# Edges grouped in blocks of 128 with a tile each, and their sums dealt singly over the turn

## The chip, the core and the metric

One core of a Trainium2 chip runs the kernel. The metric is the device time of one launch in microseconds, as the median of several runs. TensorE multiplies matrices (clock 2.4 GHz when granted in full), VectorE, ScalarE and POOL (GpSimd) work element by element, SyncE (SP) and POOL issue transfers. Each engine has its own queue and works it off in order; they wait for each other by semaphores.

## The reference

6250 nodes with rows x of 512 values and 100,000 edges (src, dst), sorted by nothing that the kernel may rely on, go through three parts:

```python
edge_index = jnp.stack([src, dst])
xn = _layernorm(x, axis=-1)
x = x + gnn(xn, edge_index) + mix(xn)          # then ffn(x)
# gnn: h = relu(xn @ W1 + b1) @ W2 + b2 ; h + segment_sum(h[dst], src)
# mix: layer norm, k, q, v, attention by exponential features of k and q,
#      projection, then layer norm, gelu MLP, both with residual
# ffn: layer norm, pairwise means of the row (haar), interpolation, fc1, gelu, fc2, back, residual
```

The change touches only the sum over edges: each node's row gets the sum of the hidden rows (256 values of relu(xn @ W1 + b1)) of its edges' far ends, and the count of its edges for the bias. W2 is applied after the sum.

## The kernel before, in words

The 6250 nodes are 50 tiles of 125 rows; a step is two tiles, 25 steps to a pass. The sums live in SBUF as `ACC`, 257 words for each tile (`RW`), the last being the edge count.

**First pass** (up to about 470 us): keys and norms of every step, the hidden rows, written to the DRAM tensor `hidden_rows` as pairs of 16-bit halves; beside it VectorE sorts the edges by tile (lines 1329 to 1356), and from turn `SORTED` on `rank_part` and TensorE's `sort_part` list the groups: which tile each belongs to (`pair_off`, the offset into `ACC`), which rows are to be gathered (`row_of`) and which of the 125 rows of its tile each edge adds to (`lane_of`).

**A pair** is a group of 256 edges, two blocks of 128, that all add to one tile. There are E // 256 + NT = 440 pairs, 50 of them for the remainders at the tiles' ends. For pair n, POOL issues two gathers of 128 rows into a ring of 12 pairs (line 583; `RING`), VectorE makes one-hot tables of 128 x 125 for both blocks, eight tables in one instruction for four pairs (line 1591), TensorE multiplies table and rows, four products that accumulate in one bank (`groups`, lines 810 to 813), and VectorE adds the bank to the tile's sums (line 1609). The banks alternate between BE and BH, so pair n waits for the add of pair n - 2 (`pe.wait_ge(g_add, n)`). The tile's offset is known only at run time: for every four pairs VectorE's sequencer loads four offsets into registers (line 1601), and each add also waits for the one before it (line 1607).

**Order of the work around it.** Nothing schedules at run time: the pairs are dealt over the turns by `pair_counts` and, in a turn, over fixed places by `spread`. 8 pairs stand ahead of the second pass, 8 in each of its 25 turns, 8 behind it; the third pass has 8 in each turn. A step's rows may be finished only when its sums are complete, so the last stages of a step (W2, layer norm, fc1, fc2: lines 950 to 1004 on TensorE, `add_b2`, `x1_rows`, `ll_rows`, `out_rows` on VectorE) lag `LAG` = 23 turns behind. After the third pass's 25 turns come 23 turns that hold only these last stages, the tail, and 6 of them have 4 pairs each.

In a turn of the **second pass** TensorE does: value products of the first tile (line 835 and two more), pair 0, those of the second tile, pair 1, the next step's q product (698), pair 2, its fold (685), pair 3, transposes (853), q product, pair 4, fold, pair 5, output products (865), pair 6, output products, pair 7. VectorE does: sums of the exponentials (1683 to 1692), scaled rows (1696), adds of pairs 0 to 4 with a one-hot table behind every fourth, low halves of x (1386), squares and folds of the next step (1510, 1502), the add of pair 5, the output rows (1710) of the first tile, pair 6, of the second, pair 7, statistics (1634 to 1640).

In a turn of the **third pass** TensorE does features (917), 2 pairs, features, 2 pairs, second MLP product (926), 2 pairs, second MLP product, transposes (904), 2 pairs; VectorE: skip rows (1737, 1739), adds, rows of the MLP (1747), adds. ScalarE does exponentials, gelus and copies out of PSUM. SP loads x_t, x, y_rows and z_rows and stores results.

## Time and profile before

| | |
|---|---|
| median of 3 runs | 1844.07 us (1843.81 to 1848.31) |
| the profiled execution, its own time | 1847.16 us |
| its span, first to last instruction | 1845.3 us |
| granted TensorE clock, mean | 0.957 |
| TensorE busy | 1658.0 us (90%) |
| VectorE busy | 1188.5 us (64%) |
| POOL busy | 1062.9 us (58%) |
| ScalarE busy | 430.1 us (23%) |
| chain that ended last | PE 39%, DVE 20%, DMA 16%, POOL 15%, issue 8% |
| first pass | up to about 470 us |
| second pass | about 480 to 1045 us |
| third pass | about 1061 to 1610 us |
| tail | to 1845 us |

PE is TensorE, DVE VectorE, ACT ScalarE. A busy share is one over stages with different limits, so each stage is read by itself. "Issue" is time in which an engine waited for nothing that the profile shows. `DVEq` is VectorE's sequencer: it loads registers and waits, and the engine behind it may still be at work. Line numbers are those of the kernel before.

### The profile page before, as it was taken

To read this page: it belongs to the slowest core of one execution; us is meant where nothing else is said; L and a number is where in the kernel's file an instruction comes from. 1 tells how busy PE (TensorE), PEld (TensorE's weight loads), DVE (VectorE), ACT (ScalarE), POOL (GpSimd) and SP (SyncE) were. 2 spreads that over 40 slices of the span, in tenths; PEclk is the share of its full clock that TensorE was granted. 3 is DMA by queue.
4 is the path that set the end of the run, shared out by engine and by line. 5 is a ranking of instruction groups with operands and counts; after the bars stand their busy time and mean duration, and the time that the engine had idled before them with its cause. 6 is when DMAs were issued, how large, how long until landed. Compare 5 with 4: busy or idle time off the path is not lost.

```text
span 1845.3 us, 23861 instructions
## 1 busy us (share of the span) xinstructions
PE 1658.0 (90%) x8107; PEld 1233.6 (67%) x8107; DVE 1188.5 (64%) x2470; ACT 430.1 (23%) x880; POOL 1062.9 (58%) x1101
## 2 busy tenths in 40 slices
PE   5998998899898999999999699899998998879996
PEld 3777777677677787787777466666666665645443
DVE  6799999885355667667666444344444445669886
ACT  2243444344101111111111122111221111123332
POOL 3023333333577677777777777777777777752000
PEclk8998999999899999999999799999999999989998
DMA  6023222222346555565565655556555655443332
GB/s 185 14 82 107 81 87 84 76 78 77 109 139 191 163 179 172 172 187 173 168 186 156 200 172 174 169 176 174 172 174 171 176 179 174 148 139 128 117 119 86
DMA packets 87389, 263.51 MB, mean 143 GB/s; under 512 B 18751, under 2 KB 20799, under 8 KB 87270
## 3 DMA queue, kind: packets, MB, share of 16 engines
q0 software_dynamic: 43456, 119.44, 23.3%
q1 hardware_dynamic: 43814, 142.56, 22.6%
q8 instruction: 66, 1.08, 0.2%
q14 instruction: 53, 0.43, 0.1%
HBM read 217.13 MB, written 44.80 MB: 142 GB/s over the span
## 4 chain that ended last, share of the span: by engine, by line
PE 39%; DVE 20%; DMA 16%; POOL 15%; issue 8%; ACT 1%; DVEq 0%; SPq 0%; POOLq 0%; ACTq 0%
POOL sb_weights L583 14%; DVE sb_weights L1329 7%; DMA sb_weights<-hidden_rows,sb_weights 6%; PE bank L926 4%; PE bank L917 3%; DMA sb_step<-z_rows 3%; DMA sb_step<-x_t 3%; PE bank L865 3%; DMA sb_weights<-z_rows 3%; PE bank L835 2%; PE bank L836 2%; PE bank L837 2%; DVE sb_step L1510 2%; PE bank L685 1%; PE bank L686 1%
## 5 line engine op out<-in xcount | busy, mean ns | idle before, releaser
L583 POOL DMA_INDIRECT sb_weights<-hidden_rows,sb_weights x880 | 898.6, 1021 | 279.6 <-issue 243.9
L1609 DVE TENSOR_TENSOR sb_acc<-sb_acc,bank 125x257 f32 x220 | 92.5, 420 | 240.9 <-PE bank L813 187.9
L926 PE MATMUL bank<-sb_weights,sb_step 128*125 128x512 f32 x400 | 190.8, 622 | 0.7 <-ACT sb_weights L1266 0.7
L917 PE MATMUL bank<-sb_weights,sb_step 128*128 128x250 f32 x800 | 185.5, 385 | 5.7 <-issue 3.0
L1329 DVE TENSOR_TENSOR sb_weights<-sb_weights 128x512 f32<-128x512 f32 x256 | 172.5, 715 | 3.6
L917 PEld LDWEIGHTS bank<-sb_weights,sb_step 128*128 128x128 f32 x800 | 151.8, 195 | 28.9 <-issue 11.0
L1609 DVE TENSOR_TENSOR sb_acc<-sb_acc,turn_bank 125x257 f32 x220 | 92.5, 420 | 120.6 <-PE turn_bank L813 98.3
L550 POOL TENSOR_SCALAR sb_const<-sb_const 125x2 f32<-125x2 f32 x25 | 9.4, 376 | 273.4 <-ACT sb_step L1091 273.4
L685 PE MATMUL bank<-sb_w_parts,sb_x_high 128*125 128x512 f32 (+1 forms) x400 | 140.3, 351 | 0.0
L698 PE MATMUL bank<-sb_w_parts,sb_x_high 128*125 128x256 f32 (+1 forms) x300 | 105.4, 351 | 35.0 <-DVE sb_step L1510 32.2
L686 PE MATMUL bank<-sb_w_parts,sb_x_high 128*125 128x512 f32 (+1 forms) x400 | 136.0, 340 | 0.0
L687 PE MATMUL bank<-sb_w_parts,sb_x_low 128*125 128x512 f32 (+1 forms) x400 | 135.6, 339 | 0.0
L1591 DVE TENSOR_TENSOR sb_weights<-sb_const,sb_weights 128x1000 f16<-128x1000 f16 x110 | 131.4, 1195 | 0.0
L1107 ACT ACTIVATE sb_step<-sb_step 125x256 f32<-125x256 f32 x100 | 50.8, 508 | 337.5 <-DVE sb_step L1502 337.5
L926 PEld LDWEIGHTS bank<-sb_weights,sb_step 128*125 128x125 f32 x400 | 75.4, 198 | 80.8 <-issue 79.6
L810 PE MATMUL turn_bank<-sb_weights 128*125 128x257 f16 x220 | 64.1, 292 | 54.0 <-DMA sb_weights<-hidden_rows,sb_weights 44.5
L592 POOL TENSOR_TENSOR sb_step<-sb_step,sb_const 125x2 f32<-125x2 f32 x25 | 19.3, 770 | 160.6 <-DVE sb_step L1778 160.5
L700 PE MATMUL bank<-sb_w_parts,sb_x_low 128*125 128x256 f32 (+1 forms) x300 | 97.0, 323 | 0.0
L699 PE MATMUL bank<-sb_w_parts,sb_x_high 128*125 128x256 f32 (+1 forms) x300 | 96.8, 323 | 0.0
L865 PE MATMUL bank<-sb_const,sb_step 128*125 128x512 f32 x200 | 94.6, 595 | 0.0
L810 PE MATMUL bank<-sb_weights 128*125 128x257 f16 x220 | 62.4, 284 | 34.8 <-DVE sb_acc L1609 22.0
L1386 DVE TENSOR_TENSOR sb_x_low<-sb_step,sb_x_high 128x1000 fp32r<-128x1000 f32 x50 | 65.2, 1305 | 42.8 <-ACT sb_x_high L1117 42.2
(296 smaller groups left out, 3542.7 us busy)
## 6 DMA issues: line engine op xcount, KB each, us to landing
sb_step<-x SPq DMA_DIRECT2D x63, 500.0 KB
sb_step<-x_t SPq DMA_DIRECT2D x50, 500.0 KB, 7.2
sb_weights<-hidden_rows,sb_weights POOLq DMA_INDIRECT x880, 4.5
y_rows<-sb_step SPq DMA_DIRECT2D x25, 500.0 KB
sb_step<-y_rows SPq DMA_DIRECT2D x25, 500.0 KB
z_rows<-sb_step SPq DMA_DIRECT2D x25, 500.0 KB
sb_weights<-z_rows SPq DMA_DIRECT2D x13, 500.0 KB
out<-sb_weights SPq DMA_DIRECT2D x13, 500.0 KB
```

Of the source, the lines that this page charges most:

```text
L583: pool.indirect_dma_start(out=ring[:, n % RING * 2 + h, 0:HID], out_offset=None, in_=table, in_offset=bass.IndirectOffsetOnAxis(ap=row_of[ ...
L685: pe.matmul(bk, high, rhs(0, c), start=c == 0, stop=False)
L686: pe.matmul(bk, high, rhs(1, c), start=False, stop=False)
L687: mm = pe.matmul(bk, low, rhs(0, c), start=False, stop=c == KC - 1)
L698: pe.matmul(outs[c], high, first, start=c == 0, stop=False)
L810: pe.matmul(bk[0:P, 0:RW], one_hot, row[:, LOW_AND_ONE], start=True, stop=False)
L865: mm = pe.matmul(banks[m][0:P, :], qpT[:, c, m * P:(m + 1) * P], pmat[:, c, :], start=False, stop=c == KH - 1)
L917: last = pe.matmul(bk[:, (c % 2) * 250:(c % 2) * 250 + 2 * P], mlp1_w[:, k, c * 128:(c + 1) * 128], hT3[:, t.s, k, :], start=k == 0, stop= ...
L926: mm = pe.matmul((BC, BD)[m][0:P, :], gT3[:, k, m * P:(m + 1) * P], mlp2_w[:, k, :], start=k == 0, stop=k == KC - 1)
L1329: sort_op(dve.tensor_tensor(half(target, c, lo), a, b, op))
L1591: dve.tensor_tensor(hit[q % 2], iota_h.unsqueeze(1).to_broadcast([128, 2 * BP, P]), lane_of.rearrange("p n h -> p (n h)")[:, q * 2 * BP:(q ...
L1609: dve.tensor_tensor(dst, dst, (BE, BH)[n % 2][0:P, 0:RW], ALU.add).then_inc(g_add, 1)
```

## The change

- A group is now one block of 128 edges with a tile of its own: 781 + 50 = 831 groups, taken as 416 pairs, 832 gathers instead of 880. The two groups of a pair may belong to different tiles.
- Each group accumulates in one bank, two products instead of four; the first group of every pair is in BE, the second in BH. TensorE waits for the add of the group that last used the bank: the corresponding one of the pair before.
- VectorE adds each group: 832 adds instead of 440. Offsets are loaded for four groups at a time: 208 loads instead of 110.
- The one-hot tables of four pairs are eight instructions of 128 x 125 with the lane as a scalar of each row.
- `pair_counts` gives 8 pairs to every turn of the third pass and none to the tail. In the third pass the 8 places of a turn have one pair each; four of them are in the middle of the features and the second MLP products.
- In the listing of the first pass the edges' ends are cut into two 16-bit parts each, the picks are 16 in two rounds of eight, the products run on 16-bit operands.

```diff
-PAIRS = E // 256 + NT
+BLOCKS = E // 128
+GROUPS = BLOCKS + NT
+PAIRS = (GROUPS + 1) // 2
...
-        third.append(min(8 if len(third) < STEPS else 4, PAIRS - start - sum(third)))
+        third.append(min(8, PAIRS - start - sum(third)))
...
-                        pool.wait_ge(g_mm, n - RING + 2)
+                        pool.wait_ge(g_mm, 2 * (n - RING) + 3)
...
-                    if n >= 2:
-                        pe.wait_ge(g_add, n)
                     for h in (0, 1):
-                        bk, one_hot, row = (BE, BH)[n % 2], hit[n // BP % 2][:, n % BP * 2 + h, :], ring_h[:, n % RING * 2 + h]
-                        if h == 0:
-                            pe.matmul(bk[0:P, 0:RW], one_hot, row[:, LOW_AND_ONE], start=True, stop=False)
-                        mm = pe.matmul(bk[0:P, 0:HID], one_hot, row[:, HIGH], start=False, stop=False)
-                        if h == 1:
-                            mm = pe.matmul(bk[0:P, 0:RW], one_hot, row[:, LOW_AND_ONE], start=False, stop=True)
-                    mm.then_inc(g_mm, 1)
+                        if n > 0:
+                            pe.wait_ge(g_add, 2 * n + h)
+                        bk, one_hot, row = (BE, BH)[h], hit[n // BP % 2][:, n % BP * 2 + h, :], ring_h[:, n % RING * 2 + h]
+                        pe.matmul(bk[0:P, 0:RW], one_hot, row[:, LOW_AND_ONE], start=True, stop=False)
+                        pe.matmul(bk[0:P, 0:HID], one_hot, row[:, HIGH], start=False, stop=True).then_inc(g_mm, 1)
...
+                    if c == 2 * i:
+                        groups(between)
...
+                    if m == 0:
+                        groups(between)
...
-                counts = spread(THIRD[v], 4)
+                counts = spread(THIRD[v], 8)
...
-                    features(steps[a], 0)
-                    groups(counts[0])
+                    features(steps[a], 0, counts[0])
+                    groups(counts[1])
...
-                    mlp2(steps[a], 1)
+                    mlp2(steps[a], 1, counts[6])
...
-                    for q in range(4):
-                        mm = dve.tensor_scalar(pick[:, q, :], pair_at, part4[:, q:q + 1], None, ALU.is_equal)
...
+            def blocks_picked(i, done):
+
+                for q in range(8):
+                    mm = dve.tensor_scalar(pick[:, q, :], pair_at[:, i * PAIRS:(i + 1) * PAIRS], part8[:, q:q + 1], None, ALU.is_equal)
...
-                dve.tensor_tensor(hit[q % 2], iota_h.unsqueeze(1).to_broadcast([128, 2 * BP, P]),
-                                  lane_of.rearrange("p n h -> p (n h)")[:, q * 2 * BP:(q + 1) * 2 * BP].unsqueeze(2).to_broadcast(
-                                      [128, 2 * BP, P]), ALU.is_equal).then_inc(hits, 1)
+                for k in range(2 * BP):
+                    g = 2 * BP * q + k
+                    mm = dve.tensor_scalar(hit[q % 2][:, k, :], iota_h[:, :], lane_of[g // PAIRS][:, g % PAIRS:g % PAIRS + 1], None,
+                                           ALU.is_equal)
+                mm.then_inc(hits, 1)
...
-                for n in range(added[0], added[0] + count):
-                    if n % BP == 0:
+                for i in range(2 * added[0], 2 * (added[0] + count)):
+                    if i % BP == 0:
...
-                    dve.wait_ge(g_mm, n + 2)
-                    if n > 0:
-                        dve.wait_ge(g_add, n + 1)
-                    dst = ACC[0:P, bass.ds(offs[n], RW)]
-                    dve.tensor_tensor(dst, dst, (BE, BH)[n % 2][0:P, 0:RW], ALU.add).then_inc(g_add, 1)
-                    if n % BP == BP - 1 and n // BP + 2 < BATCHES:
-                        one_hots(n // BP + 2)
+                    dve.wait_ge(g_mm, i + 2)
+                    if i > 0:
+                        dve.wait_ge(g_add, i + 1)
+                    dst = ACC[0:P, bass.ds(offs[i], RW)]
+                    dve.tensor_tensor(dst, dst, (BE, BH)[i % 2][0:P, 0:RW], ALU.add).then_inc(g_add, 1)
+                    if i % (2 * BP) == 2 * BP - 1 and i // (2 * BP) + 2 < BATCHES:
+                        one_hots(i // (2 * BP) + 2)
...
                     skip_rows(steps[a])
+                    add_groups(counts[0])
                     if 0 <= b + 1:
                         x1_rows(steps[b + 1])
-                    add_groups(counts[0] + counts[1])
+                    add_groups(sum(counts[1:5]))
                     if 0 <= b:
                         out_rows(steps[b])
                     if 0 <= b + 1:
                         ll_rows(steps[b + 1])
-                    add_groups(counts[2])
+                    add_groups(sum(counts[5:7]))
                     z_rows(steps[a])
-                    add_groups(counts[3])
+                    add_groups(counts[7])
```

## Rows read from the trace of the kernel before

**Rows 1.** Page, costliest groups: count | busy us, mean ns | idle before
```profile
L583 POOL DMA_INDIRECT sb_weights<-hidden_rows,sb_weights x880 | 898.6, 1021 | 279.6 <-issue 243.9
...
L1609 DVE TENSOR_TENSOR sb_acc<-sb_acc,bank 125x257 f32 x220 | 92.5, 420 | 240.9 <-PE bank L813 187.9
...
L1609 DVE TENSOR_TENSOR sb_acc<-sb_acc,turn_bank 125x257 f32 x220 | 92.5, 420 | 120.6 <-PE turn_bank L813 98.3
...
L1591 DVE TENSOR_TENSOR sb_weights<-sb_const,sb_weights 128x1000 f16<-128x1000 f16 x110 | 131.4, 1195 | 0.0
```

**Rows 2.** Windows in the second and the third pass
```profile
core 0: us, PE busy (x) PEld busy (x) DVE busy (x) ACT busy (x) POOL busy (x), PEclk, DMA share, GB/s
740.00:840.00 100.00, 99.72 (x585) 79.31 (x584) 67.94 (x174) 13.10 (x20) 77.15 (x76) 1.00 0.59 177
1300.00:1400.00 100.00, 92.02 (x416) 63.26 (x415) 41.68 (x65) 19.32 (x38) 76.83 (x77) 0.97 0.59 176
```

**Rows 3.** Timeline of VectorE over one turn of the second pass
```profile
723.94 0.42 DVE L1609 TENSOR_TENSOR sb_acc<-sb_acc,bank 125x257 f32 x1 [1.74 <-issue]
...
724.56 0.42 DVE L1609 TENSOR_TENSOR sb_acc<-sb_acc,turn_bank 125x257 f32 x1 [0.20 <-DVE sb_acc L1609]
...
730.84 1.20 DVE L1386 TENSOR_TENSOR sb_x_low<-sb_step,sb_x_high 128x1000 fp32r<-128x1000 f32 x1 [0.67 <-ACT sb_x_high L1117]
...
732.63 0.48 DVE L1502 SCALAR_TENSOR_TENSOR sb_step<-bank,sb_const 125x256 f32<-125x256 f32 x1
...
735.41 0.75 DVE L1710 SCALAR_TENSOR_TENSOR sb_step<-bank,sb_const 125x512 f32<-125x512 f32 x1
...
737.51 1.28 DVE L1634 BATCH_NORM_STATS2 sb_const<-sb_step 125x6 f32<-125x512 f32 x2
...
743.03 0.42 DVE L1609 TENSOR_TENSOR sb_acc<-sb_acc,bank 125x257 f32 x1 [1.71 <-PE turn_bank L813]
```

**Rows 4.** Timeline of TensorE over the same turn: start us, us, instruction
```profile
722.23 0.27 PE L810 MATMUL turn_bank<-sb_weights 128*125 128x257 f16 x1
...
729.01 0.27 PE L810 MATMUL bank<-sb_weights 128*125 128x257 f16 x1
...
733.46 1.88 PE L865 MATMUL bank<-sb_const,sb_step 128*125 128x512 f32 x4
...
735.17 0.27 PE L810 MATMUL turn_bank<-sb_weights 128*125 128x257 f16 x1
```

**Rows 5.** Lines 1634 and 1737: ns min/median/max, first and last start
```profile
L1634 DVE BATCH_NORM_STATS2 sb_const<-sb_step x50: 665/680/692, 543.4 to 1044.0; 125x6 f32<-125x512 f32 x50
...
L1737 DVE TENSOR_TENSOR sb_step<-sb_step x25: 1210/1218/1265, 1063.2 to 1589.3; 125x1024 f32<-125x1024 f32 x25
```

**Rows 6.** Line 1601, the register load, around 741 and around 746.5 us
```profile
L1601 DVEq TENSOR_LOAD <-sb_const x1: 2168/2168/2168, 740.6 to 740.6; - x1
...
L1601 DVEq TENSOR_LOAD <-sb_const x1: 340/340/340, 746.5 to 746.5; - x1
```

**Rows 7.** Lines 1459 and 1542, instructions of one tensor and a scalar
```profile
L1459 DVE TENSOR_SCALAR sb_weights<-sb_const x4: 221/222/227, 60.1 to 60.5; 128x128 f32<-128x128 f32 x4
...
L1542 DVE TENSOR_SCALAR sb_weights<-sb_weights,sb_const 128x440 f32<-128x440 f32 x4 | 1.5, 446 | 0.0
```

**Rows 8.** Timeline around 1615 us: two gathers and a one-hot instruction
```profile
1612.61 0.95 POOL L583 DMA_INDIRECT sb_weights<-hidden_rows,sb_weights  x1 [0.30 <-issue]
...
1614.92 1.19 DVE L1591 TENSOR_TENSOR sb_weights<-sb_const,sb_weights 128x1000 f16<-128x1000 f16 x1
...
1615.12 1.82 POOL L583 DMA_INDIRECT sb_weights<-hidden_rows,sb_weights  x1 [0.30 <-issue]
```

**Rows 9.** Timeline of VectorE in the tail: line 1806, once a turn
```profile
1639.59 0.42 DVE L1806 SCALAR_TENSOR_TENSOR sb_step<-bank,sb_step 125x256 f32<-125x256 f32 x1
...
1693.96 0.42 DVE L1806 SCALAR_TENSOR_TENSOR sb_step<-bank,sb_step 125x256 f32<-125x256 f32 x1
...
1754.49 0.42 DVE L1806 SCALAR_TENSOR_TENSOR sb_step<-bank,sb_step 125x256 f32<-125x256 f32 x1
```

More of the change, by code:

```diff
@@ L906, in transposes, with features @@
                     last.then_inc(tr, 1)
-            def features(t, i):
+            def features(t, i, between):
                 bk = (BA, BB)[i]
@@ L1048, in _ @@
                         transposes(steps[a + 1])
-                    groups(counts[3])
+                    groups(counts[7])
                     if a + 1 == STEPS:
@@ L1061, in _ @@
                         x1_opened(steps[b + 2], 0)
-                    groups(counts[0])
                     fc1(steps[b])
```

126 lines of the change are left out of this document (65 added, 61 removed).

## The prediction

> **What bounds the kernel now.** I read the profile in this order: the costliest groups, the windows, the timelines of VectorE and TensorE over one turn of the second pass, the rows of a few single lines, and last the tail. The costliest groups [rows 1] show two things. The gathers on POOL cost 898.6 us of work and 243.9 us of issue time between them: (898.6 + 243.9) / 880 = 1.30 us each, so a turn of 8 pairs (16 gathers) asks for 20.8 us of POOL. The adds into the sums are 440 at 0.42 us and the one-hot tables 110 at 1.195 us, both on VectorE.
>
> The windows [rows 2] say which of these counts where. In the second pass (740 to 840 us) TensorE is busy 99.72 of 100 us at full clock, VectorE 67.94, POOL 77.15. In the third (1300 to 1400) TensorE has 92.02, and POOL starts 77 gathers in 100 us, 1.30 us each again: 20.8 us a turn. A turn of the second pass takes 19.1 us in the timeline (723.94 to 743.03 [rows 3]) and 20.8 us on the mean of the pass, (1044.0 - 0.6 - 543.4) / 24 [rows 5]; a turn of the third takes (1589.3 - 1063.2) / 24 = 21.9 us [rows 5], the last three of them being longer. So TensorE sets the pace first, and POOL from the point where the 12 pairs of gathers ahead are used up. VectorE is the bound in neither; its order is what matters here.
>
> **The wait that the change adds.** Before, pair n may be computed when pair n - 2 has been added. After, each group of 128 edges has a bank of its own and TensorE waits for group i - 2: it can be one pair ahead of VectorE, no longer two. In a turn of the second pass, TensorE has pair 0 between the two value products and pair 1 behind the second. VectorE adds pair 0 only behind the statistics and the scaled rows of line 1696. In the rows, pair 1 starts on TensorE at 722.23 [rows 4] and pair 0 is added at 723.94 to 724.36 [rows 3]: harmless before, a stall of 2.1 us after even with nothing else changed. Queued behind that wait on TensorE are the next step's products (lines 698 and 685), and for them wait VectorE's lines 1510 and 1502, behind which stand the last adds and lines 1710 and 1634. That closes a loop, which I now time.
>
> *Leg A, add of group 0 to line 1502.* The add takes 0.42, the semaphore about 0.1 (an estimate: half of the 0.20 that an add waits for the one before it [rows 3]). TensorE then goes from pair 1 to pair 4 in 729.01 - 722.23 = 6.78 us [rows 4], plus 0.4 because the second group of pair 1 waits for the second add, 0.62 us behind the first (724.56 - 723.94) and not 0.22. Pair 4 starts at 7.7, is ready at 8.25, its two adds take 0.62 + 0.33 and end at 9.2; line 1386 and 1510 take 732.63 - 730.84 = 1.79. Together 11.0 us.
>
> *Leg B, line 1502 to line 1634.* Now 737.51 - 732.63 = 4.88 us [rows 3]. After, the adds of pair 5 stand at 1.46 and 2.08, the second ends at 2.50; only then may the second group of pair 6 be computed, so the second output product starts at 2.82 and ends 735.17 - 733.46 = 1.71 later, about 4.6 (733.46 [rows 4]). Its reading (line 1710) starts at 4.7 where it stood at 735.41 - 732.63 = 2.78: 1.92 later. The extra add of pair 7 costs 0.62. Leg B: 7.4 us. The one-hot calls in it are costed below at no change.
>
> *Leg C, line 1634 to the next add of group 0.* 743.03 - 737.51 = 5.52 us [rows 3], unchanged.
>
> The loop is 11.0 + 7.4 + 5.5 = 23.9, say 24.0 us, against 19.1 in these rows.
>
> **Register loads.** Line 1601 loads four offsets per instruction; there are 4 in a turn after, 2 before. One took 340 ns, another in the same place of the order every turn 2168 ns (at 740.6, behind a dense run of short instructions) [rows 6], and the latter is in leg C already. The two new ones stand ahead of pairs 4 and 6. At 340 ns both are hidden (behind the product of pair 4, behind line 1710); at 2168 ns the first delays pair 4's adds by 1.7 us, the second pair 6's reading by 1.1. Both ends: 24.0 and 26.8. They follow one-hot calls and the reads of line 1502, runs that are dense but short, so I take 0.5 of these 2.8: **24.5 us a turn**. If the load in leg C were short too, the loop would be 22.2.
>
> **One-hot calls.** Eight calls of 128x125 in f16 with a per-row scalar replace one 128x1000 instruction (1195 ns [rows 1]). No row has this form. The nearest is the 128x128 instruction of line 1459, whose scalar is a constant: 222 ns, four of them starting at 60.1 to 60.5, 0.14 us apart [rows 7]; 8 x 0.14 = 1.1 us, about the 1.195 us of now. From the other side, 446 ns at 440 elements [rows 7] would be over 3 us a batch if nothing overlapped; I take the near row, nothing saved and nothing lost, with 0.1 to 0.2 a call as its bounds (-0.3 to +0.5 us a batch).
>
> A gather that ran beside the one-hot instruction took 1.82 us (1615.12, the instruction from 1614.92 [rows 8]) where the mean is 1.02 [rows 1]. The Trainium skill, SBUF — State Buffer, section "SBUF: two separate sides", says VectorE instructions in a two-port mode keep GpSimd from writing its descriptors, and counts one-input scalar forms in SBUF among those; by that rule the new calls block as the old one does, and POOL keeps its 1.30 us a gather, against this change. If they don't block, the gathers could fall to 0.95 + 0.30 = 1.25 us [rows 8], 20.0 us a turn, and that is used in the rival below.
>
> **The sum, on the profiled execution (span 1845.3 us, its own time 1847.16, median of the runs 1844.07).**
> - Listing of edges in the first pass: the keys are cut into four f16 parts rather than two, 16 picks rather than 4 (446 ns or less each [rows 7]), more columns. 12 x 0.45 = 5.4 us at most for picks, plus about 3 for the rest, part of it beside TensorE's work: **+5** (0 to 9).
> - The two runs of 4 pairs ahead of the second pass and the 8 behind it: each pair costs 0.62 us more of VectorE in lockstep, but gathers limit them now: **0** (-3 to +5).
> - Second pass: 24 turns x (24.5 - 20.8) = **+88**. The mean of 20.8 holds turns that wait for x_t or gathers; both are hidden in a 24.5 us turn.
> - Third pass: the loop there is short. VectorE does lines 1747, two adds, one-hots, 1737 and 1739 between two turns, some 1.1 + 2 x 1.2 + 0.9 us behind the last adds, and TensorE comes to the second pair of the next turn after some 5 us; I put the wait at 1.6 us (an estimate; 0 to 3) on a turn of about 19 (0.92 x 20.8 [rows 2]): 20.9, just under the 20.8 to 21.2 of the gathers that bind now. With the ring of gathers full after a slow second pass: **-5** (-15 to +15).
> - The last three turns, where lines 1767 to 1798 stand between the adds: a pair in the middle of the features and one in the middle of the second product wait for adds that VectorE makes behind that work, about 4 us a turn: **+11** (+4 to +20).
> - The tail: 6 turns lose 4 pairs each. With pairs the interval of line 1806 is (1693.96 - 1639.59) / 5 = 10.87 us, without (1754.49 - 1693.96) / 7 = 8.65 [rows 9]: 5 x 2.2 = 11 us, and the first turn of the tail, where two adds stand ahead of line 1784, 4 more: **-15** (-10 to -19). What is late next is the load of z_rows, which sets the turns without pairs.
>
> Sum: 5 + 0 + 88 - 5 + 11 - 15 = **+84 us**, 1844 + 84 = **1928 us**. 48 gathers fewer are worth nothing by themselves: they are those of the tail, and the path to the end of the third pass keeps 832.
>
> **The rivals.**
> 1. *Slow loop*: both new loads take 2.2 us, or a one-hot call 0.28 us: 26.8 us a turn, 24 x 2.3 = 55 us more, 1983 us. For it: the 2168 ns row. Against: the 340 ns row, which also stands next to a one-hot. Chance 0.17.
> 2. *Short loop*: all loads take 340 ns, the loop is 22.2, 24 x 2.3 = 55 us less, and 5 less elsewhere: 1868 us. Against: the same place has the long load every turn. Chance 0.13. The Trainium skill, DMA: Bandwidth & Descriptors, "Latency and other measured facts", gives such a load a floor of about 600 ns; by it a turn would be 22.5 and the time near 1880. The 340 ns row is under that floor and the 2168 ns row far above it.
> 3. *Faster*: the loop stays hidden behind the gathers. It decides at 20.8 us a turn: if VectorE's chain is shorter than that, the second pass costs nothing, the gathers at 1.25 instead of 1.30 us give 0.8 us in some 25 turns, 20 us, and the tail 15; less 7 for listing and last turns: about 1816 us. Against: the 2.1 us stall stands in the rows as they are, and three adds come on top. Chance 0.06.
> 4. *No difference*: a loop near 22 whose cost the tail and the full ring give back, or the wait acting on the pair and not the group, so that TensorE stays two pairs ahead: about 1844. Chance 0.04.
>
> **How the numbers follow.** Forecast 0.60, the rivals 0.17, 0.13, 0.06 and 0.04. Range 1868 to 1990: from the short loop to just over the slow one, leaving out the two that end near or below the present time and the outer ends of the small terms. About 0.3%, 5.5 us, is what can be told from no change here. Slower 0.90, same 0.04, faster 0.06.
>
> **What would show it.** In the second pass: intervals of line 1634 of about 24.5 us, TensorE idle 2 to 3 us a turn ahead of pair 1 and 1 to 2 ahead of pair 6, both put down to the adds of line 1609; VectorE nearly without idle time; POOL waiting for TensorE. Intervals of line 1737 near 21; intervals of line 1806 of 8.7 us from the second turn of the tail on. The prediction is wrong if the intervals of line 1634 stay at 20 to 21, or if the stalls appear but some other turn gives the time back.

## The result, and the profile after

The changed kernel takes **1961.13 us** in the median of nine runs (1945.96 to 1967.84), against 1846.53 (1839.19 to 1850.41, ten runs) before: a ratio of **1.0616, 95% interval 1.0588 to 1.0644**. The forecast was 1928 in a range of 1868 to 1990. The profiled execution took 1954.55 us with a span of 1952.4, 107.1 us over the span before.

The costliest groups of the page after, to be read against [rows 1]:

```profile
L585 POOL DMA_INDIRECT sb_weights<-hidden_rows,sb_weights x832 | 826.8, 994 | 384.3 <-issue 211.5
L1621 DVE TENSOR_TENSOR sb_acc<-sb_acc,bank 125x257 f32 x416 | 174.5, 419 | 269.7 <-PE bank L815 212.1
L814 PE MATMUL bank<-sb_weights 128*125 128x257 f16 x416 | 121.5, 292 | 151.8 <-DVE sb_acc L1621 144.2
L1621 DVE TENSOR_TENSOR sb_acc<-sb_acc,turn_bank 125x257 f32 x416 | 175.9, 423 | 86.1 <-DVE sb_acc L1621 80.7
```

The gathers have 104.7 us more idle time than before (384.3 against 279.6) though 48 of them are gone, the adds are 832 of the old length, and TensorE's group products (line 814) stand 144.2 us for the adds of line 1621. Windows in the same places as [rows 2] say where:

```profile
core 0: us, PE busy (x) PEld busy (x) DVE busy (x) ACT busy (x) POOL busy (x), PEclk, DMA share, GB/s
740.00:840.00 100.00, 83.47 (x457) 65.14 (x456) 68.40 (x222) 10.07 (x16) 61.84 (x64) 0.94 0.47 145
1300.00:1400.00 100.00, 93.27 (x441) 64.68 (x440) 64.10 (x181) 20.99 (x40) 76.85 (x77) 1.00 0.61 178
```

In the second pass TensorE falls from 99.72 to 83.47 busy and POOL from 77.15 to 61.84; neither VectorE (68.40) nor any other engine is full. That is a loop of waits. In the third pass TensorE is where it was (93.27 against 92.02), though VectorE does half as much again (64.10 against 41.68). The starts of the two lines that mark the turns, against [rows 5]:

```profile
L1646 DVE BATCH_NORM_STATS2 sb_const<-sb_step x50: 668/678/695, 553.7 to 1166.1; 125x6 f32<-125x512 f32 x50
...
L1749 DVE TENSOR_TENSOR sb_step<-sb_step x25: 1205/1215/1225, 1180.7 to 1701.4; 125x1024 f32<-125x1024 f32 x25
```

The second pass takes (1166.1 - 0.7 - 553.7) / 24 = 25.5 us a turn (20.8 before). One of its turns on VectorE, with the same steps as in [rows 3]:

```profile
833.65 0.68 DVE L1646 BATCH_NORM_STATS2 sb_const<-sb_step 125x6 f32<-125x512 f32 x1
...
836.18 0.62 DVE L1708 TENSOR_SCALAR sb_step<-sb_step 125x256 f32<-125x256 f32 x2
838.83 0.42 DVE L1621 TENSOR_TENSOR sb_acc<-sb_acc,bank 125x257 f32 x1 [2.04 <-issue]
839.46 0.42 DVE L1621 TENSOR_TENSOR sb_acc<-sb_acc,turn_bank 125x257 f32 x1 [0.20 <-DVE sb_acc L1621]
...
850.77 0.48 DVE L1503 SCALAR_TENSOR_TENSOR sb_step<-bank,sb_const 125x256 f32<-125x256 f32 x1
...
858.44 1.28 DVE L1646 BATCH_NORM_STATS2 sb_const<-sb_step 125x6 f32<-125x512 f32 x2
...
864.20 0.42 DVE L1621 TENSOR_TENSOR sb_acc<-sb_acc,bank 125x257 f32 x1 [2.02 <-issue]
```

Leg A is 850.77 - 838.83 = 11.94 (11.0 forecast), leg B 858.44 - 850.77 = 7.67 (7.4), leg C 864.20 - 858.44 = 5.76 (5.5). On TensorE the same turn has the two stalls that the prediction named, ahead of pair 1 and of pair 6. The last column is idle time and what ended it:

```profile
839.40 0.45 PE L814 MATMUL bank<-sb_weights 128*125 128x257 f16 x1 [2.90 <-DVE sb_acc L1621]
...
852.79 0.29 PE L814 MATMUL bank<-sb_weights 128*125 128x257 f16 x1 [1.09 <-DVE sb_acc L1621]
```

The product at 839.40 is 0.45 us long, that at 852.79 is 0.29. The reason is something that the prediction did not have: for 3.4 us from 838.86 on, that is from half a microsecond before the stall ends, TensorE's granted clock is 0.50, that is 1.2 and not 2.4 GHz. Windows over that stretch and the one after it:

```profile
838.86:842.27 3.41, 2.87 (x10) 2.33 (x11) 1.67 (x4) 0.00 (x0) 1.07 (x2) 0.50 0.61 219
842.27:845.68 3.41, 3.41 (x33) 3.41 (x31) 1.13 (x3) 0.00 (x0) 2.31 (x3) 1.00 0.57 178
```

Every turn from 760 us on has such a stretch, most of them one. Before the change only the last of the last 20 turns had one of that length.

Where the 107.1 us lie, from the starts of the marking lines in the traces (us; "rest" is from the last turn of the third pass to the end of the span). The columns e1 to e9 are the runs of the next section:

```
                                before   after    e1      e3      e5      e6      e7      e9
last key sum of the first pass   467.2   469.2   468.1   470.6   467.1   467.9   471.2   468.4
to the first statistics           76.2    84.5    83.0    84.0    76.4    76.4    83.7    80.0
second pass, 24 intervals        500.1   611.8   544.3   519.4   498.0   499.7   505.9   504.3
to the third pass                 19.8    15.2     9.0    15.2    10.0    20.3    15.2    15.2
third pass, 22 intervals         465.8   451.7   458.6   450.4   461.7   467.5   451.1   449.9
its last two                      60.3    69.0    58.7    70.0    54.9    56.2    61.3    59.1
rest                             256.0   251.0   257.3   248.4   257.0   255.7   242.7   243.3
span                            1845.3  1952.4  1879.0  1857.9  1825.0  1843.6  1831.0  1820.2
```

### The profile page after: what moved, and what is told of

It reads as the page before. It is cut to its first block, busy times and chain, and to the rows that moved or that the text cites. A ratio compares the mean times of both kernels' runs of the same rounds, so it can differ in the third digit from the quotient of the medians.

```text
span 1952.4 us, 25696 instructions
## 1 busy us (share of the span) xinstructions
PE 1687.0 (86%) x8052; PEld 1232.4 (63%) x8052; DVE 1376.3 (70%) x3603; ACT 428.9 (22%) x880; POOL 989.0 (51%) x1053
## 3 DMA queue, kind: packets, MB, share of 16 engines
q0 software_dynamic: 41168, 113.34, 20.7%
## 4 chain that ended last, share of the span: by engine, by line
PE 41%; DVE 37%; issue 9%; DMA 8%; POOL 3%; DVEq 2%; ACT 1%; SPq 0%; POOLq 0%; ACTq 0%
PE bank L929 8%; DVE sb_weights L1330 6%; DVE sb_acc L1621 6%; PE bank L918 4%; DVE sb_weights L1603 3%; DVE sb_step L1511 3%; DMA sb_weights<-z_rows 3%; DMA sb_step<-z_rows 3%; PE bank L866 2%; PE turn_bank L814 2%; PE bank L814 2%; POOL sb_weights L585 2%; DVE sb_x_low L1387 2%; PE bank L815 2%; DVE sb_step L1503 2%
## 5 line engine op out<-in xcount | busy, mean ns | idle before, releaser
L585 POOL DMA_INDIRECT sb_weights<-hidden_rows,sb_weights x832 | 826.8, 994 | 384.3 <-issue 211.5
L1621 DVE TENSOR_TENSOR sb_acc<-sb_acc,bank 125x257 f32 x416 | 174.5, 419 | 269.7 <-PE bank L815 212.1
L814 PE MATMUL bank<-sb_weights 128*125 128x257 f16 x416 | 121.5, 292 | 151.8 <-DVE sb_acc L1621 144.2
L1621 DVE TENSOR_TENSOR sb_acc<-sb_acc,turn_bank 125x257 f32 x416 | 175.9, 423 | 86.1 <-DVE sb_acc L1621 80.7
L814 PEld LDWEIGHTS bank<-sb_weights 128*125 128x125 f16 x416 | 58.6, 141 | 227.7 <-issue 220.2
L700 PE MATMUL bank<-sb_w_parts,sb_x_high 128*125 128x256 f32 (+1 forms) x300 | 112.6, 375 | 34.4 <-DVE sb_step L1511 31.6
L814 PE MATMUL turn_bank<-sb_weights 128*125 128x257 f16 x416 | 124.3, 299 | 10.0 <-DVE sb_acc L1621 1.4
L815 PE MATMUL turn_bank<-sb_weights 128*125 128x256 f16 x416 | 118.9, 286 | 0.0
L815 PE MATMUL bank<-sb_weights 128*125 128x256 f16 x416 | 118.8, 286 | 0.0
L1200 ACT COPY sb_step<-bank 128x500 f32<-128x500 f32 x25 | 14.4, 577 | 455.1 <-PE bank L854 455.1
L701 PE MATMUL bank<-sb_w_parts,sb_x_high 128*125 128x256 f32 (+1 forms) x300 | 103.6, 345 | 0.0
```

Of the source, the lines that this page charges most:

```text
L585: pool.indirect_dma_start(out=ring[:, n % RING * 2 + h, 0:HID], out_offset=None, in_=table, in_offset=bass.IndirectOffsetOnAxis(ap=row_of[ ...
L700: pe.matmul(outs[c], high, first, start=c == 0, stop=False)
L814: pe.matmul(bk[0:P, 0:RW], one_hot, row[:, LOW_AND_ONE], start=True, stop=False)
L815: pe.matmul(bk[0:P, 0:HID], one_hot, row[:, HIGH], start=False, stop=True).then_inc(g_mm, 1)
L1621: dve.tensor_tensor(dst, dst, (BE, BH)[i % 2][0:P, 0:RW], ALU.add).then_inc(g_add, 1)
```

## The experiments

The theory: TensorE may be only one pair ahead of VectorE, and with VectorE's order of work that closes a loop in each turn of the second pass. The rivals: the extra adds, register loads and one-hot calls cost by themselves; the dealing to eight places costs; the clock does. All ratios are to runs of the kernel before.

**e1_wait_alone.** The kernel before, with the wait alone:

```diff
-                    if n >= 2:
-                        pe.wait_ge(g_add, n)
+                    one_ahead = n < TURN + sum(SECOND)
+                    if n >= 2 - one_ahead:
+                        pe.wait_ge(g_add, n + one_ahead)
```

> The kernel before, with one thing of the change: up to the end of the second pass TensorE may be only one pair ahead of VectorE (it waits for the add of pair n - 1 where it waited for pair n - 2). No extra adds, loads or calls. Theory (the wait closes a loop through VectorE's order): the loop is the one of the prediction without what the second add and load of each pair cost, leg A about 10.0, leg B about 6.0, leg C 5.5, so 21.5 us a turn where the pass has 20.84, the whole 10 to 40 us slower than before, about 1865; TensorE stands some 2 us a turn ahead of pair 1, put down to the adds, and its granted clock falls there once a turn if the stall is what makes it fall. Rival (the new work on VectorE is what costs, not the wait): turns of 20.8, the time within 5 us of before.

Measured: 1881.25 us, ratio 1.0191 (1.0158 to 1.0224). Turns of 22.7 us on the mean and of 22.2 once the pass runs evenly, longer than the 21.5 expected; the time is 16 us over the 1865 expected, within its bounds. The stall is there without any added work, in TensorE's timeline:

```profile
835.96 0.29 PE L811 MATMUL turn_bank<-sb_weights 128*125 128x257 f16 x1 [1.80 <-DVE sb_acc L1610]
```

and the granted clock stays at 1.00, in a window of one turn:

```profile
840.00:862.20 22.20, 19.66 (x118) 15.59 (x117) 13.59 (x34) 2.52 (x4) 16.55 (x17) 1.00 0.57 164
```

So the wait alone carries 44.2 of the 111.7 us of the second pass, and 6.8 of the 8.3 us ahead of it (76.2 to 83.0: two runs of four pairs, each pair now waiting for the adds of the one before). The expectation left open whether the clock falls with the stall: here it doesn't. The rival, that the added work is all of the cost, fails; but the wait is not all of it either.

**e2_first_pair_early.** The changed kernel with pair 0 added first in VectorE's turn:

```diff
                 own2.start(t)
+                add_groups(counts[0])
...
-                add_groups(counts[0] + counts[1])
+                add_groups(counts[1])
```

> The changed kernel, with the two adds of pair 0 moved in VectorE's order from behind the scaled rows (line 1708) to the start of a turn of the second pass. Same work, same waits. Theory (the loop goes through the stall ahead of pair 1): 2.5 to 4 us a turn less, 21.5 to 23 where the turns are 25.5, 60 to 95 us in all, about 1885; the stall ahead of pair 6 stays, and the half clock once a turn goes with the stall ahead of pair 1. Rival (VectorE has too much to do in a turn, whatever the order): turns over 25, no more than 10 us gained.

Measured: 1914.13 us, ratio 1.0353 (1.0312 to 1.0394); turns of 23.9 us, 1.6 less than after the change. Less than expected, but far from the rival's 10 us in all. The stall ahead of pair 1 is gone. The one ahead of pair 6 has grown from 1.1 us to 2.1 in the median, as the adds of pair 5 still stand behind the squares and line 1503:

```profile
797.05 0.29 PE L814 MATMUL bank<-sb_weights 128*125 128x257 f16 x1 [2.24 <-DVE sb_acc L1621]
```

And the low clock did not go, it now comes with this stall: it is in 11 of the last 20 turns; nine of them take 24.3 us in the median, the nine without it 22.4. The register load ahead of pair 0 also fell from 2.4 us to 0.34, now that it no longer stands behind the short instructions that lead to line 1708.

**e3_adds_in_order.** The changed kernel with VectorE's turn in TensorE's order:

```diff
                 own2.start(t)
+                add_groups(counts[0])
...
-                add_groups(counts[0] + counts[1])
-                add_groups(counts[2] + counts[3] + counts[4])
+                add_groups(counts[1] + counts[2] + counts[3])
+                if not last:
+                    q_squares(next_step(t), 0)
+                add_groups(counts[4])
                 if more:
                     low_parts(Step(2, t.u + 2))
                 if not last:
-                    q_rows(next_step(t))
+                    q_squares(next_step(t), 1)
                 add_groups(counts[5])
+                if not last:
+                    q_scaled(next_step(t))
```

> The changed kernel, with VectorE's work of a turn of the second pass in the order in which TensorE gives it: pair 0 at the start, pairs 1 to 3 behind the scaled rows, then the first squares, pair 4, the low parts, the second squares, pair 5, and only then the two scaled rows of line 1503. Theory: both stalls go, a turn takes what the 16 gathers ask for, 20.0 to 21.0 us, and as the third pass and the tail are shorter than before the time is 1830 to 1860, about that of the kernel before. Rival (VectorE's work bounds the turn): about the time of the run that moves pair 0 alone, or over 1900.

Measured: 1864.56 us, ratio 1.0108 (1.0078 to 1.0138), a little over the range expected. The even turns are 21.0 us, the clock is back, and the engines are full with all 16 adds, 4 loads and 16 calls a turn still there:

```profile
740.00:840.00 100.00, 96.97 (x558) 73.80 (x557) 82.40 (x264) 12.56 (x20) 75.46 (x76) 1.00 0.55 177
```

VectorE is now busy 82.40 of 100 us and the turn is shorter. So its work never bound the turn; its order did. The theory stands.

**e4_one_table.** The changed kernel with one instruction for the one-hot rows of 8 blocks (and the lanes kept in f16, as that instruction reads them):

```diff
-                for k in range(2 * BP):
-                    g = 2 * BP * q + k
-                    mm = dve.tensor_scalar(hit[q % 2][:, k, :], iota_h[:, :], lane_of[g // PAIRS][:, g % PAIRS:g % PAIRS + 1], None,
-                                           ALU.is_equal)
-                mm.then_inc(hits, 1)
+                g = 2 * BP * q
+                lanes = lane_of[g // PAIRS][:, g % PAIRS:g % PAIRS + 2 * BP]
+                dve.tensor_tensor(hit[q % 2], iota_h.unsqueeze(1).to_broadcast([128, 2 * BP, P]),
+                                  lanes.unsqueeze(2).to_broadcast([128, 2 * BP, P]), ALU.is_equal).then_inc(hits, 1)
```

> The changed kernel, with the one-hot rows of 8 blocks written by one instruction again in place of 8 calls. Theory (the calls cost 1.4 us a batch against 1.2, and neither form matters beside the loop): the turn shorter by 0 to 0.5 us, the time 0 to 15 us below the changed kernel. Rival (the calls fill VectorE's queue, and their writes hold up the gathers or the register loads behind them): 20 us or more below it.

Measured: 1938.49 us, ratio 1.051 (1.0474 to 1.0547), 23 us under the changed kernel: by the numbers the rival's. The turns say why. They come in two sizes, next to each other, with the same instructions on every engine:

```profile
884.33:908.25 23.92, 20.07 (x117) 15.54 (x117) 16.86 (x43) 2.52 (x4) 16.64 (x17) 1.00 0.51 153
908.25:932.12 23.87, 20.07 (x117) 15.51 (x117) 16.87 (x43) 2.54 (x4) 16.63 (x17) 1.00 0.49 152
932.12:957.97 25.85, 21.66 (x117) 17.12 (x117) 16.89 (x43) 2.52 (x4) 16.89 (x18) 0.93 0.48 145
```

Each window is one turn. With the clock at 1.00 it takes 23.9 us; with one stretch at 1.2 GHz in it (0.93 on the mean) 25.85. The changed kernel has the same two sizes, but the long one more often:

```profile
708.00:731.99 23.99, 20.08 (x118) 15.52 (x117) 17.57 (x57) 2.62 (x4) 16.07 (x17) 1.00 0.48 153
...
807.17:833.05 25.88, 21.65 (x118) 17.04 (x117) 17.20 (x57) 2.52 (x4) 15.43 (x17) 0.93 0.46 141
```

So the form of the one-hot rows is worth nothing at full clock, and what e4 gains in the second pass comes with the clock, which falls in 9 of the last 20 turns and not in 16. The rival's figure came out, but not its reason. Whether the calls make the clock fall more often is taken up with e10.

**e5_calls_alone.** The other way round: the kernel before, with the calls alone:

```diff
-        row_of, lane_of = in_edge(PAIRS, 2, dt=I32), in_edge(PAIRS, 2, dt=F16)
+        row_of, lane_of = in_edge(PAIRS, 2, dt=I32), in_edge(PAIRS, 2)
...
-                dve.tensor_tensor(hit[q % 2], iota_h.unsqueeze(1).to_broadcast([128, 2 * BP, P]),
-                                  lane_of.rearrange("p n h -> p (n h)")[:, q * 2 * BP:(q + 1) * 2 * BP].unsqueeze(2).to_broadcast(
-                                      [128, 2 * BP, P]), ALU.is_equal).then_inc(hits, 1)
+                lanes = lane_of.rearrange("p n h -> p (n h)")
+                for k in range(2 * BP):
+                    g = 2 * BP * q + k
+                    mm = dve.tensor_scalar(hit[q % 2][:, k, :], iota_h[:, :], lanes[:, g:g + 1], None, ALU.is_equal)
+                mm.then_inc(hits, 1)
```

> The kernel before, with one part of the change alone: the one-hot rows of 8 groups written by 8 calls with a scalar per row, in place of one instruction with two inputs. In the traces so far the gathers that ran beside the one instruction were often 1.3 to 1.8 us long, and of 127 that ran mostly beside the calls none was over 1.05. Theory (the calls leave POOL alone, and the gathers bound the kernel before): 0.03 us less per gather in the some 750 gathers of the second and third pass, 15 to 25 us less in all, about 1826. Rival (the calls block as the one instruction does, or what is gained is lost to 0.2 us more of VectorE a batch): 1840 to 1855.

Measured: **1824.01 us, ratio 0.9875 (0.9855 to 0.9895)**: faster, as the theory had it, and with e9 the lowest time of all. The group of the gathers on its page, against 898.6 us at a mean of 1021 ns in [rows 1]:

```profile
L583 POOL DMA_INDIRECT sb_weights<-hidden_rows,sb_weights x880 | 872.4, 991 | 283.6 <-issue 249.7
```

And gathers beside a batch of calls in its timeline, against the 1.82 us of [rows 8]:

```profile
1412.80 0.95 POOL L583 DMA_INDIRECT sb_weights<-hidden_rows,sb_weights  x1 [0.30 <-PE turn_bank L813]
...
1413.18 1.43 DVE L1594 TENSOR_SCALAR sb_weights<-sb_const,sb_weights 128x125 f16<-128x125 f16 x8
...
1414.05 0.96 POOL L583 DMA_INDIRECT sb_weights<-hidden_rows,sb_weights  x1 [0.31 <-issue]
```

In e4, where the one instruction is back, a gather beside it is long again:

```profile
1409.16 1.19 DVE L1603 TENSOR_TENSOR sb_weights<-sb_const 128x1000 f16<-128x1000 f16 x1
1409.47 1.71 POOL L585 DMA_INDIRECT sb_weights<-hidden_rows,sb_weights  x1 [0.30 <-issue]
```

Taken over whole traces, it is the order of the two starts that decides. The gathers from 640 us on that ran for over 0.3 us beside the one-hot rows:

```
                                   started inside: over 1.05 us     started before: over 1.05 us
before  one instruction, L1591     61 of 64, median 1.46 us         none of 51
e4      one instruction, L1603     71 of 73, median 1.62 us         none of 30
after   8 calls                    none of 133, wherever they started
e5      8 calls                    1 of 134, wherever they started
```

The long gathers end 0.83 us in the median after the one instruction does (132 gathers in these two traces, 0.81 to 0.91), wherever in it they started: they are held until it ends, and not slowed.

The gathers lose 26.2 us of work (898.6 - 872.4), and as they pace the kernel before from the second half of the second pass to the end of the third, 20.3 us of span go. One part of the change was a gain, covered by the loss of the other.

**e6_eight_alone.** The kernel before, its third pass dealt to eight places:

```diff
-                counts = spread(THIRD[v], 4)
+                counts = spread(THIRD[v], 8 if a < STEPS else 4)
...
-                    features(steps[a], 0)
-                    groups(counts[0])
+                    features(steps[a], 0, counts[0])
+                    groups(counts[1])
```

(and so on for the other places, as in the change).

> The kernel before, with one part of the change alone: in the turns of the third pass the 8 pairs are dealt singly to eight places rather than two by two to four, and the adds in VectorE's order with them. Theory (dealing costs in the last turns alone, where the two middle pairs wait for adds behind the rows of the tail, and only with the wait one pair ahead; here TensorE may be two ahead): the last two turns within 4 us of 60, all else as before, 1840 to 1855. Rival (the places themselves cost): the last two turns 69 as after the change, 1850 to 1860. If the 14 us that the third pass gained came from the dealing, and not from a full ring of gathers, the pass shows it here: 452 rather than 466.

Measured: 1843.41 us, ratio 0.9979 (0.9961 to 0.9997): no difference to speak of. The third pass takes 467.5 us (465.8 before, 451.7 after the change) and its last two intervals 56.2. So dealing neither gives the 14 us that the third pass gained nor, by itself, costs in the last turns.

**e7_all_in_order.** As e3, with the low parts behind pair 5, and in the third pass:

```diff
-                    add_groups(counts[0])
+                    add_groups(sum(counts[0:2]))
                     if 0 <= b + 1:
                         x1_rows(steps[b + 1])
-                    add_groups(sum(counts[1:5]))
+                    add_groups(sum(counts[2:6]))
...
-                    add_groups(sum(counts[5:7]))
+                    add_groups(counts[6])
```

> The changed kernel with VectorE in TensorE's order everywhere: the second pass as in the run with adds in order, but with the low parts behind pair 5, and in the third pass pair 1 ahead of the work of line 1772 on, pair 5 ahead of that of the output rows. Theory (what is left over the kernel before is the first turns, 8 us, and the last ones, 10): the last two turns come down from 70 to 60 to 63, the turns of the second pass from 21.0 to 20.6, where the gathers bind and the third pass loses what the second gains: 1848 to 1857. Rival (the last turns are long for another reason): 1860 to 1868 as with the second pass alone in order.

Measured: **1831.92 us, ratio 0.9906 (0.9889 to 0.9923)**, below the range expected. Against e3 the second pass came down by 13.5 us (519.4 to 505.9, the even turns from 21.0 to 20.6), the last two intervals by 8.7 (70.0 to 61.3) and the rest by another 5.7 (248.4 to 242.7). The third pass lost nothing, against my expectation that the gathers would take it back: with the calls they are quick enough for both passes. With VectorE's order mended the changed kernel is faster than the one before. But that is not to the credit of the new groups: e5, the kernel before with the calls alone, took 1824.01 us beside it. The smaller groups with their dealing, in the best order tried, have not been shown to gain anything over the calls.

**e8_fewer_loads.** The changed kernel with the offsets loaded 8 at a time:

```diff
-                    if i % BP == 0:
+                    if i % (2 * BP) == 0:
...
-                            pair_off[0:1, i:i + BP], engines=[mybir.EngineType.DVE], min_val=0, max_val=(NT - 1) * RW,
+                            pair_off[0:1, i:i + 2 * BP], engines=[mybir.EngineType.DVE], min_val=0, max_val=(NT - 1) * RW,
...
-                        offs.update(zip(range(i, i + BP), here))
+                        offs.update(zip(range(i, i + 2 * BP), here))
```

> The changed kernel with the offsets of the adds loaded 8 at a time, so 2 register loads in a turn where there are 4. Theory (the two extra loads take 0.34 us each and are hidden in good part): turns 0 to 0.7 us shorter, the time 0 to 17 us below the changed kernel, 1944 to 1961. Rival (each load stops VectorE's queue for more than its 0.34 us): 30 us or more below it.

Measured: 1998.67 us, ratio 1.0811 (1.079 to 1.0831), 37 us **slower** than the changed kernel where both expectations were below it. The loads ahead of pair 0 and ahead of pair 4 in a turn of e8 (ns min/median/max, first and last start):

```profile
L1613 DVEq TENSOR_LOAD <-sb_weights x1: 3067/3067/3067, 861.3 to 861.3; - x1
...
L1613 DVEq TENSOR_LOAD <-sb_weights x1: 595/595/595, 873.4 to 873.4; - x1
```

The load ahead of pair 0 and the next one in a turn of the changed kernel:

```profile
L1613 DVEq TENSOR_LOAD <-sb_weights x1: 2431/2431/2431, 836.2 to 836.2; - x1
...
L1613 DVEq TENSOR_LOAD <-sb_weights x1: 342/342/342, 841.2 to 841.2; - x1
```

A load of eight takes 0.25 us more than one of four, and 0.64 more in the bad place, which lies in leg C. The stall ahead of pair 1 grows from 2.9 to about 3.5 us, and the clock is now low for 6.8 us in each turn (0.87 over a turn of 27.07 us, the window below), twice as long as in the changed kernel. That is where the time goes: the second pass is 43.0 us longer (654.8 against 611.8) and has 81.9 us more at half speed (163.8 against 81.9), which costs half of itself, 41 us by that estimate. The slow load ahead of pair 0 is on the loop's path; what the two loads that the change added cost, this run can't tell, as it took them away and made the others longer.

```profile
860.43:887.50 27.07, 21.95 (x115) 17.32 (x114) 16.64 (x54) 2.52 (x4) 15.57 (x16) 0.87 0.43 135
```

**e9_start_too.** As e7, and the 8 pairs ahead of the second pass dealt out between the products for the attention matrices:

```diff
-            groups(TURN // 2)
             pe.wait_ge(ev("hk"), 1)
...
+                if c < KC - 1:
+                    groups(TURN // 2 - 2 if c == 0 else 1)
...
+                    if c in (1, 2):
+                        groups(1)
             mm.then_inc(ev("pe_pmat"), 1)
-            groups(TURN - TURN // 2)
```

> The kernel of the run with everything in order, and the 8 pairs ahead of the second pass dealt out too: on TensorE they stood in two runs of four, each pair waiting for VectorE's adds of the one before; now they stand singly between the products for the attention matrices, and VectorE's second four adds ahead of its reading of the second one. Theory (the first turns lose 8 us to pairs in lockstep): the stretch from the last key sum to the first statistics comes down from 83.7 to about 76 us, the time 6 to 10 us below that run, about 1824. Rival (the gathers are late there, or they bind afterwards and take it back): no more than 3 us gained, 1829 to 1833.

Measured: 1824.22 us, ratio 0.9897 (0.988 to 0.9915). The stretch came down from 83.7 to 80.0, half of what was expected. The medians are 7.7 us apart, but the ratios, each to its own runs of the kernel before, overlap almost wholly: whether it is faster than e7 stays open. The time itself is that of e5, 1824.01 us.

**e10_wait_and_calls.** The kernel before with the wait of e1 and the calls of e5, no other edit.

> The kernel before with two parts of the change: TensorE one pair ahead up to the end of the second pass, and the one-hot rows by calls. With the wait alone a turn of the second pass took 22.7 us, after the whole change 25.5. Theory (the rest is the second add and its semaphore in each pair, and the clock, not the calls): turns of 22.7 to 23.4, the time 1855 to 1880, as the calls give the gathers of the third pass some time back. Rival (the calls lengthen the loop, with the register load behind them): turns over 24, the time over 1890.

Measured: 1903.52 us, ratio 1.0324 (1.0304 to 1.0343), turns of 24.05 us: the rival's numbers. Yet its reason, a longer loop, is hardly in the trace. The load ahead of pair 0 is 2.2 us, as in e1, the stall ahead of pair 1 2.0 against 1.8, and again there are two sizes of turn, one window each:

```profile
651.48:673.51 22.03, 20.09 (x120) 15.93 (x118) 13.93 (x49) 2.52 (x4) 14.49 (x15) 1.00 0.55 160
673.51:697.41 23.90, 21.22 (x117) 17.17 (x116) 13.91 (x49) 2.52 (x4) 16.26 (x17) 0.93 0.52 159
```

Without the low clock a turn takes 22.0 to 22.3, as in e1 (22.2); with it 23.9. It is low in 18 of the last 20 turns, in e1 in none but the last.

So the calls do cost something in this loop, and they cost it through the clock. Two pairs of runs differ in the calls alone. From e1 to e10 the time at the low clock in the second pass goes from 20.5 to 85.3 us and the pass is 33 us longer; from e4 to the changed kernel it goes from 47.8 to 81.9 us and the pass is 18.3 longer. Half of the added low time, 32 and 17 us, is nearly all of it. It is not one trace's chance: over the whole kernel the mean granted clock is 0.962 to 0.969 in the four executions of e1 and 0.945 to 0.950 in the four of e10. Why the calls tip it is not known; nothing here tests it.

Taken together, the last 20 intervals of the second pass, sorted by the time at the low clock in them (median us, number of turns; under 1 us of low clock counts as none, and last turns with 10 us or more of it are left out):

```
                        full clock    3.4 us at 1.2 GHz   6.8 us
before                  20.0 (19)     -                   22.4 (1)
e1  wait                22.2 (19)     -                   -
e10 wait, calls         22.2 (2)      23.9 (17)           -
e4  all but the calls   23.9 (11)     25.5 (8)            20.5 (1)
after                   24.0 (4)      25.7 (13)           27.1 (2)
e2  pair 0 early        22.4 (9)      24.3 (9)            25.3 (1)
e8  loads of eight      -             -                   27.4 (19)
e3  in order            21.0 (19)     -                   -
e7  all in order        20.6 (19)     -                   -
```

The change with its pairs in four places was not tried. By the code, the second of two pairs in one place would wait for adds that VectorE makes only behind later work of TensorE, so that under the new wait the dealing looks like a condition and not an option; this is argued, not shown.

## Why the prediction was right, point by point

**The mechanism** is the one forecast, and the runs show it: the wait alone makes a loop (e1), the order alone undoes it (e3, e7). The forecast turn was 24.5 us; the measured one is 24.0 at full clock and 25.5 on the mean. That the time fell into the range owes something to luck, as the sum below shows.

**The working of the loop.** In the turn shown above legs B and C were 0.3 longer than forecast each and leg A 0.9, and that 0.9 is the low clock, which falls into leg A. In a turn at full clock it is not there:

```profile
737.36 0.42 DVE L1621 TENSOR_TENSOR sb_acc<-sb_acc,bank 125x257 f32 x1 [1.32 <-issue]
...
748.23 0.48 DVE L1503 SCALAR_TENSOR_TENSOR sb_step<-bank,sb_const 125x256 f32<-125x256 f32 x1
```

Leg A is 748.23 - 737.36 = 10.87 here, against 11.0 forecast; in the same turn leg B is 7.67 and leg C 5.37, 23.9 together, the forecast's own sum of the legs. The 0.5 us put down for slow register loads on top did not come. The prediction had the two new loads ahead of pairs 4 and 6; by the code they stand ahead of pairs 2 and 6, pair 4 having had one before. Both have a median of 343 to 344 ns over the last 20 turns. Rival 1 fell with that, and rival 2 with the load in leg C, which still takes 2.4.

**The second pass**, +88 forecast, +111.7 measured. This is the term that was mis-sized, and what failed is a step that was not there: nothing was said of TensorE's clock, though stalls of 2 to 3 us were forecast for every turn. From the table: the wait 24 x (22.68 - 20.84) = 44 us; what the change adds at full clock (24.0 - 22.2 = 1.8 a turn) some 43; the clock, at some 1.7 us for each of the 16 turns that have it, some 27. That makes 114 against 111.7. The 43 are put down to the second add of each pair with its semaphore by elimination: the calls leave the full-clock turn as it is (e4, e10) and the added loads take 0.34 us; no run has the second adds alone.

**The one-hot calls**, forecast at no change. For the length of the loop at full clock that is right (22.2 with and without; 8 calls in 1.40 to 1.43 us against 1.19), but with the calls the clock is low more often, which costs 18 us of the second pass against e4. For POOL it was wrong the other way. The prediction took the reading that the calls would hold up the gathers as the old instruction does, and left the other reading to a rival with 0.06; e5 shows that other reading, 1.25% less time. The mean cost of a gather went from 1.30 us to (872.4 + 249.7) / 880 = 1.275 there and not to the rival's 1.25. The gathers beside the one instruction, counted with e5, give the reason. The Trainium skill, SBUF — State Buffer, section "Who interferes with whom", says that a VectorE instruction with two inputs in SBUF contends with a GpSimd instruction that reads SBUF. The counts with e5 agree, and so do the gathers that started inside line 1749 of the changed kernel and ran over 0.3 us beside it (13 of 13 over 1.05 us, median 1.97). The section also says that a one-input scalar form can take a two-port mode, when its operands meet certain conditions, and that this blocks too. Here the calls did not: none of the 133 gathers beside them was held. Their starts are 0.165 us apart for 125 elements, 1.3 ns each.

**The third pass**, -5 forecast, -14.1 measured, inside the bounds. Dealing gives nothing (e6). The reason given in the prediction, a ring of gathers filled by a slow second pass, is the larger part: with the slow pass and without the calls the third pass is 455.1 us in e4 and 458.6 in e1. But it is not the whole one: the calls alone give 461.7 (e5), and e7 gains as much as the change (451.1) with a second pass only 5.8 us longer than before. The prediction's own working has a slip here, as 0.92 x 20.8 + 1.6 is 20.7 and not 20.9; the turns are 20.0 us in the median, so that no more than about 0.9 of the wait of 1.6 can be in them.

**The pairs ahead of and behind the second pass**, 0 forecast with +5 at the outside: +8.3 and -4.6, +3.7 together. The +8.3 is outside the bounds. The step that failed is that the gathers limit there: with the wait alone e1 has +6.8. e9, which deals these pairs out, takes back 3.7 of e7's +7.5, so pairs in lockstep with the adds are half of it as far as is shown.

**Listing the edges**, +5 forecast, +2.0 measured. **The last turns**, +11 forecast: +8.7 in the two intervals and +8.1 from the end of them to the next start of line 1818 (24.5 us, against 16.4 to line 1806 before), 16.8 in all, inside the bounds; e7 shows that it is the order and not the work, as against e3 it takes 8.7 away in the intervals alone. **The tail**, -15 forecast: -13.1.

Sum: 2.0 + 3.7 + 111.7 - 14.1 + 16.8 - 13.1 = 107.0. The errors of the small terms cancel, 84 against 107 is almost all the second pass, and the range held because it had been drawn out to a slow loop for another reason.

## What to carry to other kernels

When an edit takes away a buffer of slack between two engines, time the loop that it closes in the order in which the two now do their work; then put the consumer's work into the producer's order before giving up on the edit. Here that turned +6% into -1% with no instruction less. And where a change has several parts, price each for every engine that it touches, and run each alone: the one-hot calls looked neutral on VectorE, and alone they were worth 1.25% on POOL, at least as much as the whole change in its best order.

## What was not expected of the hardware

- **TensorE's clock.** A stall once a turn cost more than its own length: a stretch of 3.4 us at 1.2 GHz comes with it, starting between 0.6 us before its end and 2.1 us behind it in the changed kernel, e4 and e10, and takes 1.6 to 1.9 us more (23.9 to 25.5 in e4, 22.4 to 24.3 in e2). The Trainium skill, TensorE: Matmul & The Clock Gate, section "HAM oscillation — how this bites in real kernels", tells of the same pattern with waits for DMAs; here it is waits for adds. What tips it is open: with a stall of 1.8 us in e1 the clock stayed, with 2.0 in e10 it fell in most turns, and with 2.4 to 2.5 in e4 it fell in fewer than half of them. So the length of the stall does not decide by itself.
- **Register loads.** A load of four offsets takes 0.34 us in most places and 2.2 to 2.4 behind a run of short dependent instructions; of eight, 0.60 and 3.07. Moved to the start of the turn the slow one took 0.34 as well (e2, e3), while the next one, ahead of pair 2, went from 0.34 to 0.63 in the median. What makes a load slow is open.
- **Gathers and VectorE.** A gather of 0.96 us that starts inside a 128x1000 f16 instruction with two inputs in SBUF lasts until 0.83 us after its end, up to 1.97 us in all; one that starts before it, and one beside 128x125 f16 calls with a scalar per row, stays at 0.96.
